# Two running sums in turn for the fourth layer's expert rows, added up in a stage of their own

**Trace summary.** The page is one execution under the profiler, slowest core; times in us unless marked ns, Lnnn a source line. Parts: engine busy times, 40 slices in busy tenths (PEclk is TensorE's granted clock), DMA queues, the critical chain, the costliest instruction groups (busy, mean ns, idle before and its releaser), DMA issues. The chain is left out here.

```text
span 4026.1 us, 45043 instructions
## 1 busy us (share of the span) xinstructions
PE 2099.5 (52%) x8359; PEld 1104.5 (27%) x8360; DVE 2276.1 (57%) x3312; ACT 1065.4 (26%) x1937; POOL 1718.1 (43%) x1938
## 2 busy tenths in 40 slices
PE   0000012288788789992321157777344445387776
PEld 0000002144444445551111033333222223232222
DVE  6568873177777774114576467887577777311111
ACT  0010000143433432110101056666344444211110
POOL 0005542544444442005327546665667776322222
PEclk9999995599888989996655589999766666688888
DMA  8786766523232333215743255545642221276654
GB/s 213 172 181 136 152 171 266 195 84 115 91 120 94 120 107 133 70 57 143 252 174 119 84 184 180 166 153 164 164 124 76 69 55 29 62 211 180 183 175 125
DMA packets 229969, 558.46 MB, mean 139 GB/s; under 512 B 75261, under 2 KB 100478, under 8 KB 222596
## 3 DMA queue, kind: packets, MB, share of 16 engines
q1 hardware_dynamic: 144868, 317.70, 25.1%
q0 software_dynamic: 60976, 187.20, 15.9%
q10 hardware_dynamic: 24048, 52.70, 5.5%
HBM read 636.95 MB, written 289.52 MB: 230 GB/s over the span
## 5 line engine op out<-in xcount | busy, mean ns | idle before, releaser
L1444 PE MATMUL tiles_ps_g<-tiles_wgu,tiles_xgT 128*128 (+1 forms) x2056 | 722.3, 494 | 5.0 <-DVE tiles_mid L1539 2.2
L1462 PE MATMUL tiles_ps_y<-tiles_wd,tiles_midT 128*128 (+2 forms) x1222 | 509.7, 534 | 5.5
L1444 PEld LDWEIGHTS tiles_ps_g<-tiles_wgu,tiles_xgT 128*128 128x128 f32 (+2 forms) x2056 | 322.7, 164 | 254.9 <-issue 167.2
L1795 POOL TENSOR_TENSOR all_hT<-all_hT 128x512 f32<-128x512 f32 x192 | 245.6, 1300 | 304.9 <-DVE all_hT L1753 301.1
L1486 ACT ACTIVATE tiles_xgT<-tiles_ps_x 128x512 bf16<-128x512 bf16 (+2 forms) x353 | 196.7, 557 | 555.3 <-PE tiles_ps_x L1432 544.7
L1412 POOL DMA_DIRECT2D l_y_rows<-tiles_y x289 | 168.5, 583 | 366.9 <-DVE tiles_y L1550 347.2
L732 POOL DMA_INDIRECT l_x_rows<-send_rows,send_picked x208 | 212.8, 1023 | 140.5 <-DVE send_picked L700 77.4
L1444 PE MATMUL tiles_ps_u<-tiles_wgu,tiles_xgT 128*128 x776 | 266.4, 486 | 0.0
L1536 DVE RECIPROCAL tiles_den<-tiles_den 128x192 bf16<-128x192 bf16 x192 | 259.8, 1353 | 6.6
L1432 PE MATMUL tiles_ps_x<-all_ident,tiles_xg 128*128 128x128 f32 (+1 forms) x644 | 101.1, 287 | 307.6 <-DMA tiles_xg<-l_x_rows 167.1
L1539 DVE TENSOR_TENSOR tiles_mid<-tiles_sil,tiles_ps_g 64x192 f32<-64x192 f32 x64 | 22.2, 346 | 356.3 <-ACT tiles_sil L1498 341.1
(11 more groups left out here) (304 smaller groups left out, 4513.9 us busy)
## 6 DMA issues: line engine op xcount, KB each, us to landing
tiles_wgu<-l_gate_up SPq DMA_DIRECT2D x97, 1536.0 KB
tiles_wd<-l_down SPq DMA_DIRECT2D x97, 768.0 KB
tiles_wgu<-l_gate_up_bf SPq DMA_DIRECT2D x192, 384.0 KB
l_x_rows<-route_zeros SPq DMA_DIRECT2D x24, 2048.0 KB, 29.1
tiles_wgu<-in_l_gate_up SPq DMA_DIRECT2D x64, 768.0 KB
tiles_wd<-l_down_bf SPq DMA_DIRECT2D x192, 192.0 KB
l_gate_up<-unpack_gate_up_out ACTq DMA_DIRECT2D x68, 384.0 KB
tiles_xg<-l_x_rows SPq DMA_DIRECT2D x97, 256.0 KB, 3.1
```

The source lines that it names most:

```text
L1444: last = pe.matmul(ps[b][:, 0:hi - lo], xgT[t.j][:, kt, :], home(wgu, at, kt)[:, lo:hi], start=kt == 0, stop=kt == CT - 1)
L1462: last = pe.matmul(ps_y[t.j % 2][:, :], midT[t.j][:, c, :], home(wd, at, c), start=c == 0, stop=c == IC - 1)
L1795: add = lambda a, b: pool.tensor_tensor(a, a, b, ALU.add).then_inc(self.sums, 1)
```

**Old kernel.**

- median of 3 executions: 4031.47 us (4020.13 to 4032.34)
- profiled execution, its own time: 4027.86 us
- its span in the profile: 4026.1 us
- TensorE busy: 2099.5 us (52%)
- VectorE busy: 2276.1 us (57%)
- GpSimd busy: 1718.1 us (43%)
- share of the adds' DMA in the chain that ended last: 9%
- first and last add issued: 3537.1 and 4016.0 us

**Computes.**

```python
def _moe(x, router_w, w1, v1, w2):
    ...
    wts, idx = jax.lax.top_k(probs, K)                       # K = 8 of E = 64
    wts = wts / jnp.sum(wts, axis=-1, keepdims=True)
    ...
    xg = jnp.zeros((E, C, D), x.dtype).at[e_s, pos_c].add(jnp.where(valid[:, None], x[tok_s], 0.0))   # C = 64, D = 512
    h = jax.nn.silu(jnp.einsum('ecd,efd->ecf', xg, w1)) * jnp.einsum('ecd,efd->ecf', xg, v1)          # F = 192
    y = jnp.einsum('ecf,efd->ecd', h, w2)
    yr = y[e_s, pos_c] * jnp.where(valid, w_s, 0.0)[:, None]
    return jnp.zeros((T, D), x.dtype).at[tok_s].add(yr)
```

**Modification.** A second running sum in DRAM is filled with zeros in the chain stage, next to the first, which holds the x of the residual. The tiles add into the two in turn, each with a semaphore of its own. A new stage loads both sums, adds them and stores the output.

```diff
@@ chain_stage
-            sp.dma_start(out_rows[TOKENS:, :], blank[:, 0:DIM]).then_inc(filled, 16)
+            sp.dma_start(sums[0][TOKENS:, :], blank[:, 0:DIM]).then_inc(filled, 16)
+            sp.dma_start(sums[1].rearrange("(a p) n -> p a n", p=r_out.tile),
+                         blank[:, 0:DIM].unsqueeze(1).broadcast_to([r_out.tile, TOKENS // r_out.tile + 1, DIM])).then_inc(filled, 16)
...
-                    sp.dma_start(out_rows[i * P:(i + 1) * P, :], xrow[i % 2][:, :]).then_inc(stored[i % 2], 16)
+                    sp.dma_start(sums[0][i * P:(i + 1) * P, :], xrow[i % 2][:, :]).then_inc(stored[i % 2], 16)
...
                 if step == 2:
-                    pool.wait_ge(filled, 32)
+                    pool.wait_ge(filled, 48)
@@ tiles_stage
-            facts_kept, summed = s.sem("facts_kept"), s.sem("summed")
+            facts_kept, summed = s.sem("facts_kept"), [s.sem(f"summed{j}") for j in range(2)]
...
             def facts(t):
-                after(pool, summed, 16 * (t.n - RING + 1))
+                after(pool, summed[t.j % 2], 16 * (2 * t.q - 2 + t.j // 2 + 1))
...
             def add(d):
-                after(pool, summed, 16 * d.n)
+                after(pool, summed[d.j % 2], 16 * (2 * d.q + d.j // 2))
                 s.apart(pool, y_kept, d.n + 1)
-                pool.indirect_dma_start(sums, bass.IndirectOffsetOnAxis(ap=ids[d.j][:, :], axis=0), y[d.j][:, :], None,
-                                        compute_op=ALU.add).then_inc(summed, 16)
+                pool.indirect_dma_start(sums[d.j % 2], bass.IndirectOffsetOnAxis(ap=ids[d.j][:, :], axis=0), y[d.j][:, :], None,
+                                        compute_op=ALU.add).then_inc(summed[d.j % 2], 16)
...
-                    after(dve, summed, 16 * (t.n - RING + 1))
+                    after(dve, summed[t.j % 2], 16 * (2 * t.q - 2 + t.j // 2 + 1))
@@ new
+def total_stage(nc, name, sums, out_rows):
+    N, WIDE = 4, 4 * DIM
+    with Stage(nc, name) as s:
+        parts = [[s.sb(f"part{k}{j}", [P, WIDE]) for j in range(2)] for k in range(N)]
+        parts_in, added, stored = [s.sem(f"parts_in{k}") for k in range(N)], s.sem("added"), s.sem("stored")
+        rows = lambda t: t[0:TOKENS, :].rearrange("(p a) n -> p (a n)", p=P)
+        block = s.block()
+        def load(eng, j):
+            for k in range(N):
+                eng.dma_start(parts[k][j][:, :], rows(sums[j])[:, k * WIDE:(k + 1) * WIDE]).then_inc(parts_in[k], 16)
+        @block.scalar
+        def _(act):
+            load(act, 1)
+        @block.sync
+        def _(sp):
+            load(sp, 0)
+            for k in range(N):
+                sp.wait_ge(added, k + 1)
+                sp.dma_start(rows(out_rows)[:, k * WIDE:(k + 1) * WIDE], parts[k][0][:, :]).then_inc(stored, 16)
+            sp.wait_ge(stored, 16 * N)
+        @block.vector
+        def _(dve):
+            for k in range(N):
+                dve.wait_ge(parts_in[k], 32)
+                dve.tensor_tensor(parts[k][0][:, :], parts[k][0][:, :], parts[k][1][:, :], ALU.add).then_inc(added, 1)
```

More of the change, by code:

```diff
@@ L813, in chain_stage @@
 def chain_stage(nc, name, r_in, r_out, weights, xT, hT, ident, ident_bf, ones, earlier, slot_of, weight_of, y_rows, ratio_in_dram,
-                ratio_out_dram, gw_dram, x_rows, out_rows):
+                ratio_out_dram, gw_dram, x_rows, sums):
     qwT, qdT, row_scale, out_scale = weights.qwT, weights.qdT, weights.row_scale, weights.out_scale
@@ L892, in _ @@
                     sp.wait_ge(xrow_kept, i + 1)
-                    sp.dma_start(out_rows[i * P:(i + 1) * P, :], xrow[i % 2][:, :]).then_inc(stored[i % 2], 16)
-            sp.wait_ge(filled, 32)
+                    sp.dma_start(sums[0][i * P:(i + 1) * P, :], xrow[i % 2][:, :]).then_inc(stored[i % 2], 16)
+            sp.wait_ge(filled, 48)
             for j in range(2):
@@ L1419, in _ @@
             if sums is not None:
-                pool.wait_ge(summed, 16 * n_t)
+                for j in range(2):
+                    pool.wait_ge(summed[j], 16 * n_t // 2)
                 return
@@ L1915, in _ @@
                 pool.wait_ge(weights_rounded, 2 * 16 * TILES)
-        x_rows = rows_of(3, "x", r3, FP32)
+        x_rows, sums = rows_of(3, "x", r3, FP32), [scratch(f"sums{j}", [TOKENS + r3.tile, DIM]) for j in range(2)]
         with Stage(nc, "float8") as keep:
@@ L1924, in program @@
             chain_stage(nc, "chain", r1, r3, weights, xT, hT, ident, ident_bf, ones, before_seq, slot_of, weight_of, y_rows,
-                        ratios[1], ratios[2], l3_router, x_rows, out_rows)
-        tiles_stage(nc, "tiles3", r3, FP32, 192, ident, x_rows, None, l3_gate_up, l3_down, sums=out_rows)
+                        ratios[1], ratios[2], l3_router, x_rows, sums)
+        tiles_stage(nc, "tiles3", r3, FP32, 192, ident, x_rows, None, l3_gate_up, l3_down, sums=sums)
+        total_stage(nc, "total", sums, out_rows)
 def _by_nibble(a, axis):
@@ L1998 @@
         args[name] = nc.dram_tensor(f"in_{name}", a.shape, mybir.dt.from_np(a.dtype), kind="ExternalInput").ap()
-    out = nc.dram_tensor("out_rows", [TOKENS + 64, DIM], FP32, kind="ExternalOutput").ap()
+    out = nc.dram_tensor("out_rows", [TOKENS, DIM], FP32, kind="ExternalOutput").ap()
     program(nc, out_rows=out, **args)
@@ L2002 @@
     rows = r.results[0]["out_rows"]
-    rows = rows[:TOKENS].reshape(SEQ // STEPS, BATCH, STEPS, CT, 8, 16).swapaxes(4, 5)
+    rows = rows.reshape(SEQ // STEPS, BATCH, STEPS, CT, 8, 16).swapaxes(4, 5)
     return np.ascontiguousarray(rows.swapaxes(0, 1).reshape(BATCH, SEQ, DIM))
```

**After the run.** The kernel now needs 0.71% more time.

The changed kernel is slower: 4051.58 us, median of 7 executions (4037.08 to 4060.78), against 4020.13 us, median of 7 executions (4011.05 to 4032.34) for the kernel before. The ratio is 1.0071, with a 95% interval of 1.0052 to 1.0091: between 21 and 37 us more by that interval. The profiled execution took 4055.73 us, its span is 4054.1 us, 28.0 us more than the span before.

What follows compares the result with a forecast made beforehand. The prediction took GpSimd, waiting in program order for each add's landing, to set the pace of the fourth layer's tile stage. Its sum was 4031 - 7 (tail) + 42 (last stage) + 4 (fill) = 4070 us, range 4055 to 4088 us.

Steps and rivals of the forecast that it cites:

- Nothing won in the steady part: Fourth layer's tile stage: GpSimd's copies still wait for the add issued just before, so two semaphores save 0 us there.
- 7 us at the tail: Behind the last copies adds follow each other alone; taken in turns, the last is issued some 7 us earlier.
- 42 us for the last stage: New stage at the end: some 37 us to move 12.6 MB, about 5 us for last addition, landing and stage boundary.
- 4 us for filling the second sum: Zero fill of 4.3 MB early in the third layer: some 24 us more of full DMA queues, 4 us reaching the path.
- The level of the kernel before: Start value of the sum, the time of the unchanged kernel, taken as 4031 us.
- The way to the other side: Tile stage: adds overlap, TensorE loses say 70 of 91.6 us of waits, giving 4000 us; chance of over 0.3% faster 0.04.

**Why the prediction was wrong in its size.**

The forecast was 4070 us, in a range of 4055 to 4088 us, from a kernel before of 4031 us: 39 us more. Measured were 4051.58 us, by the ratio 21 to 37 us more. The direction and the mechanism held; two terms of the sum were too large, the last stage by 8 us and the fill by 4 us, and the start value was too high by 11 us. Together they make up the 18 us of the miss and 5 us more, which is within the scatter.

**Main cause of the outcome.** The kernel is slower because the stage that adds the two sums stands at the very end, where nothing covers it, and takes 34 us, while the two sums win only 7 us. With that stage left out, and with it the second sum's rows from the output, the kernel took 4018.47 us, 0.9987 of the kernel before (0.9967 to 1.0008).

**Nothing won in the steady part: right.** The argument was that GpSimd, in program order, does the copies of tile n ahead of the add of tile n-3, and that the copies wait for the add of tile n-4, issued just before. The trace after has 325.2 us in 59 such waits, against 319.6 us in 60. With the add issued ahead of the copies, nothing else changed, the kernel with two sums took 3888.82 us, 0.9665 of the kernel before, and the adds stood 5.21 us apart instead of 7.86 us. It was the order that held the adds apart. Weight loads did not set the pace, and the DMA queue does take two adds at once: in the tail of the changed kernel an add landed within 4.5 us although another was issued behind it, no later than one alone. Most of the gain is not that of overlapping adds, though. One sum with the same exchange took 3892.13 us, with spacings of 5.76 us, so the second sum took only 0.55 us more off each.

**7 us at the tail: right.** The last four adds are issued within 6.2 us instead of 13.4 us.

**42 us for the last stage: too large, this is the step that failed.** I took 12.4 us for the 4.2 MB that an earlier stage loads, and multiplied by three to 37 us. But in that stage 4.9 us pass from the first issue at 1962.8 to the first part's use at 1967.7, and the other three parts of 1.05 MB came within 7.5 us, 2.5 us each, or 420 GB/s. So about 2.4 us of the 12.4 us are start-up, which is paid once and was counted three times: some 5 us too much. At 420 GB/s 12.58 MB are 30 us. The new stage moved them within 31 us at a mean of 406 GB/s, and from its first load to the end passed 34.0 us. That leaves 3 us around the transfers, start-up included, where I had added 5 us for the last addition, a landing and a stage boundary.

**4 us for filling the second sum: too large.** The fill landed at 2953.1 us, 6 us before the first send that waits for it, and the chain stage took 605.7 us against 606.0 us. No cost shows; the queues were fuller, but nothing on the path waited for them.

**The level of the kernel before: too high, and no step of the mechanism.** The sum began at 4031 us, the median of three executions. Seven executions had a median of 4020.13 us. With a scatter of 20 us and more, that is chance; it moved the forecast by 11 us, the largest single part of the miss.

**The way to the other side was also mis-sized.** Had the adds overlapped, I gave 4000 us, since TensorE's waits for x rows came to 91.6 us and could save no more than that. They were not a bound. With two sums and the order exchanged, the 60 spacings of the adds shrank from 465 to 313 us, by 152 us. The waits nearly vanished (3.7 us left), and TensorE, busy without a gap, was granted 1.00 of its 2.4 GHz against 0.88, so that the mean of the gate and up matmuls fell from 610 to 492 ns. By an estimate from the stretch 3540 to 3830 us, TensorE was busy 6.17 us and idle 1.58 us a tile before, and busy 5.21 us afterwards: some 95 us of the 152 us are idle time gone, and some 58 us are faster work. The Trainium skill, page TensorE: Matmul & The Clock Gate, section "Part 1: The HAM clock gate", says that the clock stands throttled by default and that activity releases it; the traces agree, with 0.88 at 80% busy and 1.00 at 100% busy in the same stretch.

**What to carry to other kernels.**

A second accumulator, or a second semaphore, gives overlap only if the issuing engine's program order lets the second request out before the wait for the first: look at what stands between two requests, here copies into a ring buffer whose last reader was the request just issued. Exchanging two calls gave 3892.13 us with one sum (ratio 0.9666). With that done, the second sum won 40 us in the adds, and adding it up at the uncovered end took 34 us of them back; the kernel took 3888.82 us, the same within noise. When a transfer's time is scaled from a short stage, take its rate from the spacing of its later parts and add the start-up once.

**What the runs showed of the hardware that was not expected.**

An accumulating indirect DMA of 64 rows lands later when plain loads are issued just ahead of it and close behind it than when they come 0.6 us later. In the kernel before, GpSimd waited 5.3 us for a landing in the steady part, where the loads released by the copies were issued from about 0.6 us ahead of the add to 1 us behind it, and 3.0 to 3.1 us in the tail, where no loads were left. Holding those loads back until the add was issued, with the number and size of all transfers unchanged, brought 5.3 down to 4.45 us and the kernel to 3971.62 us, 0.9876 of the kernel before (0.9826 to 0.9926). So loads that are not urgent can slow the one transfer that sets the pace, merely by when they are issued. Whether it is the load of x rows ahead of the add or the weight loads behind it was not tried apart.

TensorE's waits can understate what releasing it brings when its granted clock is below full. Here 91.6 us of waits were visible before, and with two sums and the adds issued ahead of the copies 152 us were gained, as the clock went from 0.88 to 1.00.
